# A cross-attention and expert kernel: probs-times-v of two key tiles together, wide last slots, other load and router order

**Trace summary.** The page is one execution under the profiler, slowest core; times in us unless marked ns, Lnnn a source line. Parts: engine busy times, 40 slices in busy tenths (PEclk is TensorE's granted clock), DMA queues, the critical chain, the costliest instruction groups (busy, mean ns, idle before and its releaser), DMA issues.

```text
span 842.0 us, 19942 instructions
## 1 busy us (share of the span) xinstructions
PE 822.0 (98%) x6698; PEld 468.2 (56%) x6698; DVE 649.4 (77%) x860; ACT 560.6 (67%) x1053; POOL 111.0 (13%) x270
## 2 busy tenths in 40 slices
PE   7999999999999999999999999999999999999998
PEld 6888666544444444444444444444444358888886
DVE  3446567589999999999999999999999968532424
ACT  4655333488888888888888888888888963211111
POOL 3800100230000200200200200200110502000000
PEclk9999999999999999999999999999999999999999
DMA  8997555151242233223223322422320040000101
GB/s 306 316 279 227 178 158 163 69 137 49 59 90 63 47 85 79 47 67 83 59 60 79 71 60 62 88 60 47 93 57 23 21 127 14 1 0 1 51 1 50
DMA packets 55748, 74.22 MB, mean 88 GB/s; under 512 B 14093, under 2 KB 37133, under 8 KB 55713
## 3 DMA queue, kind: packets, MB, share of 16 engines
q1 hardware_dynamic: 47904, 58.53, 27.4%
q10 hardware_dynamic: 7809, 15.21, 5.4%
HBM read 56.02 MB, written 17.70 MB: 88 GB/s over the span
## 4 chain that ended last, share of the span: by engine, by line
PE 90%; DVE 2%; ACT 2%; issue 2%; DMA 2%; POOL 1%; SPq 1%; POOLq 0%; ACTq 0%; DVEq 0%
PE psum L102 28%; PE psum L1024 27%; PE psum L985 16%; PE psum L1005 14%; PE psum L374 2%; PE psum L387 1%; DVE tokTlo L586 1%; POOL vg L799 1%; DVE piece_max L1113 1%; ACT tokThi L492 1%; DMA max_rows_dram<-max_rows 1%; ACT probs L1057 1%; DMA tok<-in_ctx_dram 1%; PE psum L1245 0%; PE psum L1476 0%
## 5 line engine op out<-in xcount | busy, mean ns | idle before, releaser
L1113 DVE TENSOR_REDUCE piece_max<-psum 128x2 f32<-128x804 f32 x512 | 488.8, 989 | 34.0 <-PE psum L985 32.2
L1057 ACT ACTIVATE probs<-psum 128x512 f32<-128x512 f32 (+1 forms) x832 | 451.3, 596 | 67.0 <-PE psum L1005 39.7
L1024 PE MATMUL psum<-probs,vg 128*32 128x256 f32 (+1 forms) x3328 | 265.6, 391 | 5.4 <-POOL vg L799 3.4
L985 PE MATMUL psum<-ks,qs 48*128 48x402 f32 x1024 | 208.5, 399 | 2.1 <-DVE piece_max L1113 1.9
L1005 PE MATMUL psum<-qs,ks 50*128 50x512 f32 (+1 forms) x832 | 189.4, 438 | 1.9 <-DMA qs<-max_rows_dram 1.1
L985 PEld LDWEIGHTS psum<-ks,qs 48*128 48x128 f32 x1024 | 96.4, 183 | 112.2 <-issue 67.3
L1024 PEld LDWEIGHTS psum<-probs,vg 128*32 128x32 f32 (+1 forms) x3328 | 66.5, 107 | 122.9 <-ACT probs L1057 99.0
L1005 PEld LDWEIGHTS psum<-qs,ks 50*128 50x128 f32 (+1 forms) x832 | 89.6, 180 | 75.9 <-ACT probs L1057 69.6
L586 DVE TENSOR_TENSOR tokTlo<-psum,tokThi 128x512 fp32r<-128x512 f32 (+1 forms) x60 | 39.7, 671 | 48.2 <-ACT tokThi L492 47.7
L492 ACT ACTIVATE tokThi<-psum 128x512 fp32r<-128x512 f32 (+1 forms) x60 | 34.5, 586 | 44.3 <-PE psum L374 44.2
L799 POOL COPY vg<-v 128x192 f32 (+1 forms) x64 | 15.3, 270 | 305.6 <-PE psum L1024 305.3
(11 more groups left out here) (145 smaller groups left out, 706.5 us busy)
## 6 DMA issues: line engine op xcount, KB each, us to landing
ks<-k_parts SPq DMA_DIRECT2D x64, 200.1 KB, 3.8
tok<-in_ctx_dram ACTq DMA_DIRECT2D x11, 1024.0 KB, 7.4
ks<-k_parts SPq DMA_DIRECT2D x64, 100.1 KB, 3.6
qs<-q_parts SPq DMA_DIRECT2D x64, 64.0 KB, 3.2
raw_pv<-pv SPq DMA_DIRECT2D x32, 128.0 KB, 2.6
k_parts<-outhi SPq DMA_DIRECT2D x12, 256.0 KB, 3.0
k_parts<-outlo SPq DMA_DIRECT2D x12, 256.0 KB, 3.4
x_tok<-in_x_dram ACTq DMA_DIRECT2D x8, 256.0 KB, 8.8
```

The lines of the kernel that those rows point to most:

```text
L985: mm = pe.matmul(bank[:, half, 0:PIECE], qs[i % FOUR][rows, P * j:P * (j + 1)], ks[i % FOUR][rows, STARTS[piece]:STARTS[piece] + PIECE], s ...
L1024: mm = pe.matmul(pv_bank[32 * j:32 * (j + 1), :], vg[i % 2][0:keys(t), t, :], probs[s % FOUR][0:keys(t), S * j:S * (j + 1)], start=t == 0, ...
L1057: nc.scalar.activation(probs[s % FOUR][0:keys(t), HALF * half:HALF * (half + 1)], score_bank[n % HALVES % 3][0:keys(t), :], ACT.Exp, scale ...
L1113: nc.vector.tensor_reduce(both[:, :, step:step + 1], bank[:, :, 0:PIECE], AX.X, ALU.max).then_inc(rows_free, 1)
```

**Starting point.**

| what | before |
|---|---|
| time, median of 3 runs | 845.76 us (843.59 to 849.41) |
| profiled execution | 843.86 us, span 842.0 us |
| busy in the span: TensorE / VectorE / ScalarE | 822.0 / 649.4 / 560.6 us |
| 260 to 420 us (the loop): TensorE / VectorE / ScalarE busy of 160 us | 158.36 / 151.39 / 140.09 us |
| first product of all: idle time before it, behind tokTlo | 1.6 us |
| scores behind the load of the row maxima (max_rows_dram), once | 1.1 us |
| last transpose of `mix`, behind xn | 1.0 us |
| start of the transposes of the expert weights (L1280); end of what they read (L1409) | 727.42; 726.46 us |

**Task.**

```
x = x + attention(layernorm(x), ctx, Wq, Wk, Wv, Wo)   # x 4x256x512, ctx 4x1601x512, 32 heads, 8 kv heads, head size 16
n = layernorm(x)                                       # 1024 tokens x 512
probs = softmax(n @ gate_w.T)                          # 16 experts
vals, idx = top_k(probs, 2); w = scatter(vals / sum(vals))
h = silu(n @ g.T) * (n @ u.T)                          # 16 experts x 56
x = x + sum over the experts e of w[e] * (h[e] @ d[e])
```

**Modification.** In the first job the loads of tokens stand on two queues, the weights are loaded earlier and in four parts, the first product starts with the part that needs no low halves, and the turned tokens of the second job have four banks. ScalarE's tables for Sqrt and Exp are asked for at other places, some row steps of `project` stand elsewhere, and the load of Wo is moved behind the first group. In the loop, p_v of a group's first tile is done one slot later, with that of the second. The last 21 slots use three pairs of banks, one exp of 1024 columns, and go two by two. In `mix` the high and low half of gate_w lie side by side in one operand, so that two parts replace three; VectorE adds the two results. A third of the first expert product stands ahead of the last transpose.

```diff
+    W_COLS = ((D + P, D + 2 * P), (D, D + P), (0, D // 2), (D // 2, D))
...
-                                                        for hook in (0, 2, 4, 6)]
-    SCORE_PLACE = (N_JOBS - 1, 5)
+                                                        for hook in (0, 2, 4, 5)]
+    SCORE_PLACE = (N_JOBS - 1, 6)
...
-        return turn_banks[t if t < 4 else t % 2]
+        return turn_banks[t % (4 if t < 8 else 2)]
...
-        load_weights(0, k.wv, D + P, D + 2 * P)
-        sp.wait_ge(first_loaded[2], 16)
-        load_weights(1, k.wk, D, D + P)
-        sp.wait_ge(first_loaded[3], 16)
-        load_weights(2, k.wq, 0, D)
-        for n in range(RING):
+        load_first(nc.sync, 0)
+        load_first(nc.sync, 2)
+        load_weights(0, k.wv, D + P)
+        load_weights(1, k.wk, D)
+        sp.wait_ge(tok_loaded[1], 16)
+        load_raw(0)
+        load_raw(1)
+        load_weights(2, k.wq)
+        load_weights(3, k.wq)
+        for n in range(2, RING):
...
-                pe.wait_ge(turn_lo, t - 1)
+                pe.wait_ge(turn_lo, t - 1 if t >= 8 else t - 3)
...
+        def first_values():
+
+            for part, (p, q) in enumerate(((0, 0), (1, 0), (0, 1))):
+                if part == 0:
+                    pe.wait_ge(w_hi_done, 1)
+                    pe.wait_ge(turn_hi, 4)
+                elif part == 1:
+                    pe.wait_ge(w_ready, 1)
+                else:
+                    pe.wait_ge(turn_lo, 4)
+                for c in range(C):
+                    mm = pe.matmul(vt_bank, w[p][:, c, D + P:D + 2 * P], tokT[0][q][:, c, :],
+                                   start=part == 0 and c == 0, stop=part == 2 and c == C - 1)
+            mm.then_inc(vt_ready, 1)
...
+                if n == QUERIES[1] and m == C - 1:
+                    nc.scalar.activation(std[:, 0:1], k.eps[:], ACT.Exp)
...
-        nc.scalar.activation(std[:, 0:1], k.eps[:], ACT.Copy)
+        nc.scalar.activation(std[:, 0:1], k.eps[:], ACT.Sqrt)
+        turn(0, 0)
...
+                if m == C - 1 and (n, m) in ROW_HOOKS:
+                    k.early_step_dve(dve, ROW_HOOKS[n, m])
                 kq_part(first_product(n) + m, n)
...
+    WIDE_FROM = SLOTS - TILES - FIRST_AHEAD
...
+        return k.bank[:, (4, 6, 0)[(TILES * i + t - WIDE_FROM) % 3]:, :][:, 0:2, :]
...
-        sp.wait_ge(k.w_turned, k.w_tiles)
-        sp.dma_start(k.wo_raw[:], k.wo.rearrange("(c p) n -> p c n", p=P)).then_inc(wo_loaded, 16)
...
+            if i == 0:
+                sp.wait_ge(k.w_turned, k.w_tiles)
+                sp.dma_start(k.wo_raw[:], k.wo.rearrange("(c p) n -> p c n", p=P)).then_inc(wo_loaded, 16)
...
-            p_v(h, *divmod(TILES * i + t - BEHIND, TILES))
+            if t != BEHIND:
+                for back in ((BEHIND + 1, BEHIND) if t == BEHIND + 1 else (BEHIND,)):
+                    p_v(h, *divmod(TILES * i + t - back, TILES))
...
+        def wide_scores(h, i, t):
+            s = TILES * i + t
+            if t == 0:
+                pe.wait_ge(max_loaded[i], 32 * (h + 1))
+            if s < WIDE_FROM + 2:
+                pe.wait_ge(rows_free, k.row_pieces[1] - 1 + s - WIDE_FROM)
+            else:
+                pe.wait_ge(probs_ready, HALVES * h + 2 * (s - 2 if s >= WIDE_FROM + 3 else WIDE_FROM))
+            for half in range(2):
+                mm = pe.matmul(wide_bank(i, t)[0:keys(t), half, :],
+                               ks[i][ROWS * half:ROWS * half + SROWS, P * t:P * t + keys(t)],
+                               qs[i][ROWS * half:ROWS * half + SROWS, :], start=True, stop=True)
+            mm.then_inc(scores_ready, 2)
+
+        behind = WIDE_FROM - BEHIND
+        for pair in wide_slots():
+            for i, t in pair:
+                wide_scores(TURNS - 1, i, t)
+            for _ in pair:
+                p_v(TURNS - 1, *divmod(behind, TILES))
+                behind += 1
+        for at in range(behind, SLOTS):
+            p_v(TURNS - 1, *divmod(at, TILES))
...
+        for pair in wide_slots():
+            for i, t in pair:
+                s = TILES * i + t
+                if t == BEHIND - 1:
+                    take_pv(TURNS - 1, i - 1)
+                act.wait_ge(scores_ready, HALVES * (TURNS - 1) + 2 * s + 2)
+                nc.scalar.activation(probs[s % FOUR][0:keys(t), :].rearrange("p (a n) -> p a n", a=2),
+                                     wide_bank(i, t)[0:keys(t), :, :], ACT.Exp, scale=HD ** -0.5
+                                     ).then_inc(probs_ready, 2)
...
-            product(pe, lt_bank[b % 2], lambda p, c: k.gateT[p][:, c, :],
-                    lambda p, c: k.xnT[p][:, c, S * b:S * (b + 1)], range(C)).then_inc(lt_ready, 1)
+            for p in range(2):
+                for c in range(C):
+                    mm = pe.matmul(lt_bank[b % 2], k.gateT[:, c, :], k.xnT[p][:, c, S * b:S * (b + 1)],
+                                   start=p == 0 and c == 0, stop=p == 1 and c == C - 1)
+            mm.then_inc(lt_ready, 1)
...
+            if t == NT - 1:
+                pe.wait_ge(k.w_lo, 3)
+                pe.wait_ge(added, NT - 1)
+                k.gate_piece(pe, 0)
...
+        mark(V.tensor_tensor(logits[:], raw_logits[:, :, 0:E], raw_logits[:, :, E:], ALU.add))
...
+    def gate_piece(pe, part):
+        p, q = PARTS[part]
+        for c in range(C):
+            mm = pe.matmul(gate_bank(0), k.gT[p][:, c, 0:P], k.xnT[q][:, c, 0:WIDE], start=part == c == 0,
+                           stop=part == len(PARTS) - 1 and c == C - 1)
+        if part == len(PARTS) - 1:
+            mm.then_inc(gate_ready, 1)
```

More of the change, by code:

```diff
@@ L146, in project @@
     vt_bank, v_bank = k.bank[:, 6, :], k.bank[:, 7, :]
-    w_loaded = [sem(f"w_loaded{i}") for i in range(3)]
+    w_loaded = [sem(f"w_loaded{i}") for i in range(len(W_COLS))]
     w_ready = sem("w_ready")
@@ L242, in turned_home @@
             return k.dT_full[:, m, :].rearrange("p (c n) -> p c n", c=C)
-        return k.gateT[0][:, :, 0:E]
+        return k.gateT[:, :, 0:E]
     def width(n):
@@ L257, in tokens, with load_first, load_weights @@
         return x_tok[j][:, part] if n in QUERIES else tok[v_no(n) % 2][0:rows(n), j, part]
+    def load_first(queue, j):
+        queue.dma_start(tok[0][:, j, :], k.ctx[0, P * j:P * (j + 1), :]).then_inc(first_loaded[j], 16)
     def sync(sp):
-        def load_weights(i, w_dram, lo, hi):
-            sp.dma_start(wraw[:, :, lo:hi], w_dram.rearrange("(c p) n -> p c n", p=P)).then_inc(w_loaded[i], 16)
+        def load_weights(i, w_dram, first=0):
+            lo, hi = W_COLS[i]
+            src = w_dram.rearrange("(c p) n -> p c n", p=P)[:, :, lo - first:hi - first]
+            sp.dma_start(wraw[:, :, lo:hi], src).then_inc(w_loaded[i], 16)
         def load_raw(n):
             if n == 4:
-                sp.wait_ge(w_ready, 3)
+                sp.wait_ge(w_ready, len(W_COLS))
             if n >= RING:
@@ L326, in gpsimd @@
                                 pattern=[[-1, P]], channel_multiplier=1).then_inc(id_ready, 1)
-        for i, (lo, hi) in enumerate(((D + P, D + 2 * P), (D, D + P), (0, D))):
+        for i, (lo, hi) in enumerate(W_COLS):
             pool.wait_ge(w_loaded[i], 16)
@@ L332, in gpsimd @@
                                     ALU.subtract).then_inc(w_ready, 1)
-        pool.wait_ge(w_ready, 3)
+        pool.wait_ge(w_ready, len(W_COLS))
         nc.gpsimd.memset(k.expand[:].bitcast(F32), 0.0).then_inc(consts, 1)
@@ L353, in gpsimd @@
             k.fix_rows(pool, i)
-        for p in range(2):
-            nc.gpsimd.memset(k.gateT[p][:, :, E:].bitcast(F32), 0.0).then_inc(gate_zero, 1)
-        pool.wait_ge(gate_zero, 2)
+        nc.gpsimd.memset(k.gateT[:, :, 2 * E:].bitcast(F32), 0.0).then_inc(gate_zero, 1)
+        pool.wait_ge(gate_zero, 1)
         pool.wait_ge(w_turned, W_TILES)
@@ L412, in queries_of @@
             pe.wait_ge(turn_lo, 4 * (n + 1))
-            pe.wait_ge(w_ready, 3)
+            pe.wait_ge(w_ready, len(W_COLS))
             for m in range(C):
@@ L428, in between, with two_between @@
                 beside(n, next(hook))
+            def two_between():
+                between()
+                between()
             if n > 0:
                 between()
[L432 to L440, removed]
+                pe.wait_ge(turn_lo, 4 * (n + 1))
+                product(pe, vt_bank[:, 0:cols(n)], lambda p, c: w[p][:, c, D + P:D + 2 * P],
+                        lambda p, c: tokT[n % 2][p][:, c, 0:cols(n)], range(C), between=between).then_inc(vt_ready, 1)
+            else:
+                first_values()
             i = first_product(n)
@@ L446, in keys_of @@
             product(pe, kq_bank[i % 2][:, 0:cols(n)], lambda p, c: w[p][:, c, D:D + P],
-                    lambda p, c: tokT[n % 2][p][:, c, 0:cols(n)], range(C), between=between).then_inc(kq_ready, 1)
+                    lambda p, c: tokT[n % 2][p][:, c, 0:cols(n)], range(C),
+                    between=between if n > 0 else two_between).then_inc(kq_ready, 1)
+            if n == 0:
```

(89 more changed lines are left out.)

**Effect.** New time over old: 0.9895, so faster.

The changed kernel took 838.35 us (median of 8 runs, 835.71 to 842.64), beside 847.59 us (842.56 to 861.37) for the kernel before. The ratio is 0.9895, with a 95% interval of 0.9855 to 0.9935: faster by 1.05%, where 1.6% was predicted. Runs over 1.5% above the fastest of their kernel, here the one of 861.37 us, are left out of the ratio. In the profiled execution the span is 838.8 us, TensorE is busy for 823.0 us of it (822.0 before) and VectorE for 646.4 (649.4).

The account below looks back on a forecast made before the run. TensorE was taken to bound the kernel nearly everywhere, busy 822.0 of 842.0 us; 4.0 + 2.5 + 0.8 + 2.4 + 1.0 + 1.1 + 2.2 = 14.0 us saved gave 832 us, range 827 to 838.5.

Parts of the forecast that it names:

- the earlier first product: At the kernel's start: the first product comes earlier and gives 0.8 of its 1.6 us wait.
- the two removed waits for low halves of tokens: At the start: two waits behind tokTlo, 2.4 us, vanish through four banks and Sqrt's table already being there.
- The wait in front of each group's first p_v, 4 us to be won: Loop: p_v one slot later removes about 0.17 us waits for ScalarE's copy, 3.4 and 1.4 us; 4 us counted.
- may wait a little there: Loop: TensorE, sooner at the next scores and row step, may wait a little; 4 us still counted as won.
- a rival: Loop: TensorE still waits the skipped 0.57 us, 32 times, 18 us; 854 us. Slower by over 1%: chance 0.04.
- The last slots, 2.5 us: Last 21 slots: one 1024-column instruction takes 0.98 us instead of 1.10 us a slot, 21 times 0.12.
- The start, 0.8 + 2.4 us: Kernel's start: earlier first product gives 0.8 us; two waits behind tokTlo fall away, 2.4 us.
- The late row step and the row maxima, 1.0 + 1.1 us: Row step's 1.4 us wait behind late piece_max gives 1.0; row maxima sooner without Wo's load in front, 1.1 us.
- The router and the first expert product, 2.2 us: In mix and the expert part ahead of the last transpose: net 2.2 us won.
- The terms given, 1.9 + 0.9 - 0.5: Router part dropped, 1.9 us; expert part fills 0.9 us of transpose's wait; VectorE's router chain ends 0.5 us late.
- the 0.5 us that TensorE was to wait for VectorE's chain: Before the last transpose: VectorE's router chain, longer by an addition, ends about 0.5 us late.

**Why the prediction was right in its direction and too large.**

**The main cause of the measured outcome.** The kernel got faster by 1.05% (838.35 beside 847.59 us, ratio 0.9895) mainly because the last 21 slots of the attention use one exp of 1024 columns each and three pairs of banks. The stretch from the last row step to the product with Wo fell from 25.07 to 21.90 us; with that part alone undone the kernel took 841.87 us and was no longer clearly faster than before (ratio 0.9969, 0.993 to 1.0009). The p_v below is the product of probs and v; a group is one batch and kv head, and its first p_v was moved one slot later. The kernel gained less than predicted because two steps of the prediction failed: the later p_v cost time in the loop (4.0 us to be won, 1.9 us lost), and in the first 45 us the earlier first product and the two removed waits for low halves of tokens brought nothing (3.2 us to be won, 0.6 us lost).

**The wait in front of each group's first p_v, 4 us to be won: the sign was wrong.** The wait was seen rightly (0.17 us a group) and did vanish. The step that failed is "may wait a little there". A turn of four groups went from 65.36 to 65.63 us, 1.9 us more over seven turns. With p_v put back to its old slot the turn was 65.31 us again and the time 836.02 us. The p_v between two scores products had covered ScalarE's exp and VectorE's reduction. Without it, two row steps in a row (products from which VectorE takes maxima) took 0.74 us, and the scores took 0.60 instead of 0.33 us, because their second half needs the score bank that the exp of the slot before still reads. Moving ScalarE's copy of the sum away from there gave 65.41 us a turn, shortening VectorE's reductions by 48 of 402 columns 65.54 us, and both together 65.36 us, with the scores then taking 0.82 us: what was won ahead of the scores was waited for at the third score bank: in the run with both, its exp ended at 315.90 us and the scores' second half started at 315.95. A fourth bank was not tried. The prediction also named a rival, that without the p_v between them scores and row steps run into ScalarE and VectorE. That was the right mechanism; its size (0.57 us a group) was too large, as the net loss was 0.07 us a group.

**The last slots, 2.5 us: right mechanism, sized a little low.** 3.2 us were won. I took 0.98 us for a slot with one exp of 1024 columns; twelve of them in a row took 11.06 us, 0.92 each, though each by itself lasts 1.02 to 1.15 us, as neighbours overlap. In the old slots, 1.10 us each, half exps in a row start 0.50 us apart, and once in two slots ScalarE waited for the next scores, 0.69 us from start to start. So some 0.08 us a slot came from the longer instruction and 0.10 us from that wait, which is gone. The Trainium skill ("ScalarE: Activation LUTs", section "What ACT_TABLE_LOAD costs") gives 186 ns + 0.833 ns a column for an ACTIVATE with immediate operands and an overlap of about 93 ns back to back: as an estimate from that page 0.95 us for 1024 columns in a row and 1.04 us for twice 512. The trace agrees with the first within 0.03 us. The half exps in a row, 0.50 us each, agree with the second within 0.04 us.

**The start, 0.8 + 2.4 us: each named wait went, and nothing was won.** The step that failed is that a wait taken off in the first 45 us is time won. The first product waited 0.9 instead of 1.6 us, and the waits of 2.4 us for low halves of tokens are gone. But Wq is now asked for later, its split into high and low halves ends later, and the fifth raw expert tile, which is not asked for before that split is done, comes later too: TensorE waits 3.1 us for raw tiles. The first transpose of x for the queries, with the same work ahead of it, started at 45.34 us in the kernel before and at 45.93 us with the change (in the run with p_v put back, whose clock was full up to the loop): 0.6 us later, where 3.2 us earlier was predicted. Asking for Wq early again removed the wait for raw tiles and brought one of 2.6 us for tokens; the same transpose then started at 44.87 us. The DMA queues are 0.9 busy over the first 40 us before and after. I had taken waits off one by one in a stretch that is also limited by what the queues bring, and had not asked what the moved loads would delay.

**The late row step and the row maxima, 1.0 + 1.1 us: right.** From that transpose to the loop's first p_v it took 166.87 - 45.34 = 121.5 us before and 164.83 - 45.93 = 118.9 us in the same run. Of the 2.6 us between them about 1.7 us is lower clock of the kernel before between 100 and 110 us (5 x 0.09 + 5 x 0.25, an estimate from its clock of 0.91 and 0.75), which leaves 0.9 us for the row step. From the first p_v to the same p_v about two turns later it took 297.64 - 166.87 = 130.8 us before and 294.26 - 164.83 = 129.4 us: 1.3 us won, as the wait of 1.1 us for the load of the maxima is gone. All in all the loop is 3.4 us ahead at that p_v, 1.7 us of it at equal clock, where 5.3 us were predicted up to there.

**The router and the first expert product, 2.2 us: right in size, with other waits.** The terms given, 1.9 + 0.9 - 0.5, add up to 2.3. From the first product with Wo to the transposes of the expert weights the time fell from 41.98 to 39.95 us, 2.0 us. Of the 0.5 us that TensorE was to wait for VectorE's chain, some 0.2 us came: the chain ended at 723.60 + 0.29 us, and the transposes started at 723.94, 1.10 us after the product in front of them instead of 0.91. One wait was not foreseen: the last router product waits 0.47 us for a low half of the normalised tokens.

**The sum at full clock.** 3.2 + 2.0 + 1.7 - 1.9 = 5.0 us, where 14.0 were predicted; runs at full clock are some 6 us apart, and where the last 1 us comes from stays open. The medians are 9.2 us apart. The likely reason is that the kernel before ran more often with a lowered clock (mean granted clock 0.9926 over 38 other runs, 0.997 over the 8 runs of the change; the 8 runs behind the median of 847.59 us have no clock on record). Whether the change itself raises the clock, by shortening the wait of 1.4 us at 103 us to 0.5 us, was not tried. The kernels of the six experiments, which all keep that part of the change, had means of 0.992 to 0.998, so this stays open. That the median of 838.35 us lies just inside the predicted range (827 to 838.5) is luck, as no step of the prediction was about the clock: the 845.76 us that the prediction started from, less the 6 us won at equal clock, are 839.8 us.

**What to carry to other kernels.**

A wait that the list shows can be the smallest one in its place: before moving work out from between two products, look up which buffer the next product needs and when the engine reading it is done, since a product in between may be what hides that. When several engines are nearly full, as here at 88, 95 and 99% of the loop, relieving one can move the wait to the next, so a gain should be counted only up to the second bound. Loads moved ahead push others back; in a stretch where the queues are full, count the bytes and what becomes late, not the waits alone.

**What the runs showed of the hardware that was not expected.**

TensorE's granted clock fell after waits of 0.5 to 2.2 us, and not in every run. In the changed kernel's profile (windows; behind the five busy times stand clock, DMA share and GB/s):

```profile
33.00:38.00 5.00, 5.00 (x22) 3.94 (x21) 1.62 (x3) 2.07 (x4) 4.71 (x5) 0.66 1.00 327
...
165.00:170.00 5.00, 4.51 (x28) 2.31 (x30) 1.90 (x2) 3.48 (x7) 2.86 (x2) 0.66 0.38 125
```

The first fall followed a wait of 2.2 us for a raw tile, the second one of 0.5 us at the first scores of the loop. A mean of 0.66 is a stretch at the lower of the two levels (1.2 GHz) and the rest at 2.4 GHz; it costs about 5 x 0.34 = 1.7 us each time (an estimate from the row). With p_v put back, the same 0.5 us wait was followed by full clock. In the kernel before, a wait of 1.35 us at 103 us was followed by clocks of 0.91 and 0.75, and one as long at 41 us by 1.00. The Trainium skill ("TensorE: Matmul & The Clock Gate", section "Part 1: The HAM clock gate") says that the throttled state is the default and activity releases it, and that the moment of the change varies from run to run. Here it varied from run to run whether the clock fell at all. Runs of the one kernel before spread from 842.8 us at a clock of 1.000 to 851.4 us at 0.988. So the losses of clock between two runs are larger than most terms of the prediction's sum, and stages are better compared by the length of a repeated stretch than by the total.
